# Pair-wise small products, paired powers and earlier ranks in an eight-phase transformer kernel

### What does this kernel compute?

```python
# block 2: seven routed experts (top 2) and one shared one; hidden 512
logits = x_flat @ router_w.T
top_vals, top_idx = jax.lax.top_k(logits, TOP_K)
top_w = jax.nn.softmax(top_vals, axis=-1)
...
mixed = jnp.einsum('end,ne->nd', routed_out, combine)
mixed = mixed + jnp.mean(shared_out, axis=0)

# block 4: layer norm, quantised linear, gelu, layer norm, quantised linear
def act_quant_fake(x):
    scale = 127.0 / jnp.clip(jnp.max(jnp.abs(x), axis=-1, keepdims=True), EPS, None)
    return jnp.clip(jnp.round(x * scale), -128.0, 127.0) / scale
...
h = layernorm(x, ln1_w, ln1_b)
h = bitlinear(h, w1, b1)
h = jax.nn.gelu(h, approximate=False)
h = layernorm(h, ln2_w, ln2_b)
out = bitlinear(h, w2, b2)

# block 6: eight experts, the best one only; hidden 256
logits = tokens @ Wr + br
probs = jax.nn.softmax(logits, axis=-1)
expert = jnp.argmax(probs, axis=-1)
```

### Which lines change?

In the quantised phase the row factors and `pack` are made right behind the scales, ahead of the statistics of the hidden rows, and `statistics` stands ahead of `hidden_shift`. Products with a per-partition scalar become `tensor_reduce` with multiplication over a pair or triple of neighbouring columns, of which the constant ones are written once. In the routing phases the statistics and the power are taken for two blocks at once (`PairNorm`); the copies that mark rows with their number go from GpSimd to VectorE; the one-hot rows of four tiles come from one broadcast compare; the memset of the blank rows is gone; the tables are made inside the last step. In the first routing phase ranks and places of a block are taken one step sooner. The diff, cut to its core:

```diff
+class PairNorm:
...
+    def statistics(self, dve, i, m):
+
+        x = self.res.x
+        after(dve, self.xhat_done, 2 * m)
+        waits_end(dve, self.res)
+        for t in range(2 * TB):
+            op = dve.bn_stats(self.stats[:, t, :], x[:, bass.ds(i * TB + t, 1), :].rearrange("p a d -> p (a d)"))
+        op.then_inc(self.stats_done, 1)
...
+    def power(self, pool, m):
+
+        pool.wait_ge(self.var_done, m + 1)
+        after(pool, self.xhat_done, 2 * m)
+        pool.tensor_tensor(self.rstd[:, :], self.var[:, :], self.res.minus_half[:, :], ALU.pow).then_inc(self.rstd_done, 1)
...
+    def normalise(self, dve, i, q, m, free_sem, free_count):
+
+        dve.wait_ge(self.rstd_done, m + 1)
+        after(dve, free_sem, free_count)
+        x, first = self.res.x, q % 2 * TB
+        for t in range(TB):
+            op = dve.tensor_scalar(self.xhat[:, q, t, 0:D], x[:, bass.ds(i * TB + t, 1), :].rearrange("p a d -> p (a d)"),
+                                   self.moments[:, first + t, 0:1], self.rstd[:, first + t:first + t + 1], ALU.subtract, ALU.mult)
...
     def blank_rows(self, pool):
 
         r = self.r
-        pool.memset(self.blanks[:, :, 0:D], 0.0)
         pool.tensor_scalar(destinations(self.blanks[:, :, D]), self.res.token[:, 0, 0:r.blanks], float(r.choices * N), None, ALU.add)\
            .then_inc(self.zeros_done, 1)
 
+    def mark(self, dve, i, q, h, rows):
+
+        k = self.r.choices
+        after(dve, self.scattered[q], self.scatters() * h)
+        waits_end(dve, self.res)
+        for c in range(k):
+            op = dve.tensor_copy(destinations(rows[:, c, q, :, D]), self.dest[:, c, tiles(i)])
+        op.then_inc(self.marked, 1)
+
     def choose(self, dve, i, best):
 
+        k = self.r.choices
         after(dve, self.picked_done, i)
-        for k in range(self.r.choices):
-            for t in range(TB):
-                op = dve.tensor_scalar(self.onehot[:, k, t, :], self.res.row("iota")[:, 0:8], best[:, t, k:k + 1], None, ALU.is_equal)
+        after(dve, self.rank_ps, i)
+        iota = self.res.row("iota")[:, 0:8].unsqueeze(1).to_broadcast([P, TB, 8])
+        for c in range(k):
+            chosen = best[:, :, c].unsqueeze(2).to_broadcast([P, TB, 8])
+            op = dve.tensor_tensor(self.onehot[:, c, :, :], iota, chosen, ALU.is_equal)
+        if k == 1:
+            op.then_inc(self.mask_done, 1)
+            return
         op.then_inc(self.onehot_done, 1)
         dve.wait_ge(self.onehot_done, i + 1)
-        after(dve, self.rank_ps, i)
-        if self.r.choices == 1:
-            op = dve.tensor_copy(self.mask[:, :, :], self.onehot[:, 0, :, :])
-        else:
-            op = dve.tensor_tensor(self.mask[:, :, :], self.onehot[:, 0, :, :], self.onehot[:, 1, :, :], ALU.add)
-        op.then_inc(self.mask_done, 1)
+        dve.tensor_tensor(self.mask[:, :, :], self.onehot[:, 0, :, :], self.onehot[:, 1, :, :], ALU.add).then_inc(self.mask_done, 1)
...
-    def scatter(self, pool, i, p, h, sources):
-
-        after(pool, self.scattered[p], self.scatters() * h)
-        waits_end(pool, self.res)
-        for c in range(self.r.choices):
-            op = pool.tensor_copy(destinations(sources[c][:, p, :, D]), self.dest[:, c, tiles(i)])
-        op.then_inc(self.marked, 1)
+    def scatter(self, pool, i, p, rows):
+
         pool.wait_ge(self.row_done, i + 1)
...
+    def count_tiles(self, dve):
+
+        r, e_n = self.r, self.r.experts
+        dve.wait_ge(self.next_done, NB)
+        dve.tensor_copy(self.pad_row[:, :], self.next_row[:, :]).then_inc(self.pad_row_done, 1)
...
-                if peeled(s) + 2 < NB:
-                    ln.power(pool, s + 2)
-                if isinstance(s, int) and s == NB - 2:
+                if peeled(s) + 2 < NB and q % 2 == 0:
+                    ln.power(pool, h * 2 + q // 2 + 1)
+                if isinstance(s, int) and s == NB - 1:
                     pool.wait_ge(split_done, 2 * E0)
                     dp.blank_rows(pool)
                 pool.wait_ge(twin_done, s + 1)
-                dp.scatter(pool, s, q, h, (ln.xhat, twin))
+                dp.scatter(pool, s, q, rows)
             ln.power(pool, 0)
-            ln.power(pool, 1)
             run_fours(pool, step, NB)
             for q in range(4):
...
             def step(s, q, h):
                 p, more = q % 2, peeled(s) + 1 < NB
                 gate_up(s, p, 0)
-                dp.ranks(pe, s, bank_k)
                 gate_up(s, p, 1)
                 if more:
                     prepare(s + 1, (q + 1) % 4)
...
                     route(s + 1)
                 gate_up(s, p, 3)
                 down_proj(s, 2)
+                if more:
+                    dp.ranks(pe, s + 1, bank_k)
                 down_proj(s, 3)
 
             prepare(0, 0)
...
                 n, p = peeled(s), q % 2
-                if n + 2 < NB:
-                    ln.statistics(dve, s + 2)
                 if 1 <= n <= 2 * R0:
                     split(h * 2 + (q - 1) // 2, (q + 1) % 2, s + 2)
                 hidden(s, 0)
-                dp.place(dve, s, q, bank_k)
+                if isinstance(s, int) and s == NB - 1:
+                    dp.count_tiles(dve)
                 hidden(s, 1)
+                if isinstance(s, int) and s == NB - 1:
+                    dp.make_tables(dve, spare[:, 0:512], spare[:, 512:1024])
                 if n + 2 < NB:
                     normalise(s + 2, (q + 2) % 4, h + (q >= 2))
+                if n + 3 < NB and q % 2 == 1:
+                    ln.statistics(dve, s + 3, h * 2 + q // 2 + 2)
                 if n + 1 < NB:
                     low(s + 1, 1 - p)
                 hidden(s, 2)
...
                 if n + 1 < NB:
                     shares(s + 1)
...
                 add_shared(s)
+                if n + 1 < NB:
+                    dp.place(dve, s + 1, (q + 1) % 4, bank_k)
...
+                if isinstance(s, int) and s == NB - 4:
+                    fill = w1_raw[:, :, :].rearrange("p e n -> p (e n)").rearrange("p (a d) -> p a d", d=D)
+                    act.activation(blanks[:, :, 0:D], fill[:, 0:routed.blanks, :], ACT.Copy).then_inc(blanks_done, 1)
...
                 dve.wait_ge(affine_done, i + 1)
                 dve.tensor_reduce(amax[:, :], y[:, p, :, :], AX_X, ALU.max, apply_absolute_value=True).then_inc(amax_done, 1)
                 dve.wait_ge(amax_done, i + 1)
-                dve.tensor_scalar(step1[:, :], amax[:, :], EPS, 1.0 / 127.0, ALU.max, ALU.mult).then_inc(step_done, 1)
+                after(dve, f1_done, i)
+                dve.tensor_scalar(step1[:, :, 0], amax[:, :], EPS, 1.0 / 127.0, ALU.max, ALU.mult).then_inc(step_done, 1)
                 dve.wait_ge(step_done, i + 1)
                 after(dve, round_done, i)
-                dve.reciprocal(qs[:, :], step1[:, :]).then_inc(qs_done, 1)
-
-            def row_factors(i, p):
-
+                dve.reciprocal(qs, step1[:, :, 0]).then_inc(qs_done, 1)
                 after(dve, gelu_done, (i - 1) * TB)
-                dve.tensor_scalar(f1_slot[:, p, :], step1[:, :], wmean[:, 0:1], None, ALU.mult).then_inc(f1_done, 1)
+                dve.tensor_reduce(f1_slot[:, p, :], step1[:, :, :], AX_X, ALU.mult).then_inc(f1_done, 1)
                 dve.wait_ge(qs_done, i + 1)
                 after(dve, qT_ps, i)
-                dve.tensor_scalar(pack[:, 0:64].rearrange("p (g n) -> p g n", g=2)[:, :, 0:TB], qs[:, :].unsqueeze(1).to_broadcast([P, 2, TB]),
-                                  wscale[:, 0:1], None, ALU.mult).then_inc(inv_hi_done, 1)
-                dve.wait_ge(inv_hi_done, i + 1)
-                dve.scalar_tensor_tensor(out=pack[:, 64:64 + TB], in0=qs[:, :], scalar=wscale[:, 0:1], in1=pack[:, 0:TB].bitcast(F32),
-                                         op0=ALU.mult, op1=ALU.subtract).then_inc(inv_lo_done, 1)
+                dve.tensor_reduce(pack[:, 0:64].rearrange("p (g n) -> p g n", g=2)[:, :, 0:TB],
+                                  inverse[:, :, 1:3].unsqueeze(1).to_broadcast([P, 2, TB, 2]), AX_X, ALU.mult).then_inc(inv_hi_done, 1)
+                dve.tensor_reduce(pack[:, TB:2 * TB].bitcast(F32), inverse[:, :, 0:2], AX_X, ALU.mult).then_inc(inv_hi_done, 1)
+                dve.wait_ge(inv_hi_done, 2 * i + 2)
+                dve.tensor_reduce(pack[:, 64:64 + TB].bitcast(F32), pack[:, 0:2 * TB].bitcast(F32).rearrange("p (k t) -> p t k", k=2), AX_X, ALU.add)\
+                   .then_inc(inv_lo_done, 1)
...
             def hidden_shift(s):
                 dve.wait_ge(hrstd_done, s + 1)
                 after(dve, norm_done, s * TB)
-                dve.scalar_tensor_tensor(out=shift_h[:, :], in0=moments_h[:, :, 0], scalar=-1.0, in1=rstd_h[:, :],
-                                         op0=ALU.mult, op1=ALU.mult).then_inc(shift_done, 1)
+                dve.tensor_reduce(shift_h[:, :], moments_h[:, :, 0:3], AX_X, ALU.mult).then_inc(shift_done, 1)
...
                 dve.wait_ge(hamax_done, s + 1)
```

(132 more changed lines are left out.)

50 lines of the change are left out of this document (25 added, 25 removed).

### What did one profiled run look like?

The page is one execution under the profiler, slowest core; times in us unless marked ns, Lnnn a source line. Parts: engine busy times, 40 slices in busy tenths (PEclk is TensorE's granted clock), DMA queues, the critical chain, the costliest instruction groups (busy, mean ns, idle before and its releaser), DMA issues. The chain is left out here.

```text
span 1958.9 us, 37406 instructions
## 1 busy us (share of the span) xinstructions
PE 1419.5 (72%) x9246; PEld 1162.6 (59%) x9247; DVE 1382.0 (71%) x4715; ACT 775.5 (40%) x1944; POOL 804.0 (41%) x938
## 2 busy tenths in 40 slices
PE   4999978885999999957734434477442785776886
PEld 3888767774999999935512222356432664444554
DVE  3888678884555555569878888678786554786786
ACT  2777633331333333312246656745221232233232
POOL 1122147775344444411167777611476565111110
PEclk9999989997999999979966666679655998787555
DMA  5111001114111111123200000022211222331001
GB/s 215 44 38 43 6 23 44 40 40 97 53 53 53 54 52 51 52 87 116 65 1 1 0 0 0 1 87 83 96 37 55 67 75 64 96 99 54 22 27 38
DMA packets 95261, 104.19 MB, mean 53 GB/s; under 512 B 12756, under 2 KB 70758, under 8 KB 94280
## 3 DMA queue, kind: packets, MB, share of 16 engines
q1 hardware_dynamic: 78512, 67.58, 11.7%
q0 software_dynamic: 12928, 26.60, 4.1%
q10 hardware_dynamic: 3736, 9.07, 1.3%
HBM read 69.66 MB, written 33.54 MB: 53 GB/s over the span
## 5 line engine op out<-in xcount | busy, mean ns | idle before, releaser
L1828 POOL DMA_INDIRECT routed_back<-i_result,i_dest x140 | 135.2, 966 | 208.4 <-ACT i_result L1921 185.0
L1954 DVE TENSOR_TENSOR i_hid<-i_silu,i_bank_u 128x512 f32<-128x512 f32 x140 | 96.4, 688 | 149.2 <-ACT i_silu L1916 149.2
L1916 ACT ACTIVATE i_silu<-i_bank_g 128x512 f32<-128x512 f32 x140 | 83.7, 598 | 139.5 <-PE i_bank_u L1879 139.5
L1890 PE MATMUL i_bank_y<-down_sb,i_hid 128*128 x1120 | 136.5, 275 | 0.4 <-issue 0.4
L1890 PEld LDWEIGHTS i_bank_y<-down_sb,i_hid 128*128 128x128 f32 x1120 | 130.4, 192 | 0.6 <-issue 0.6
L1879 PE MATMUL i_bank_g<-i_x_hi,i_mine 128*128 128x256 f32 x560 | 114.2, 296 | 2.2 <-DVE i_x_lo L1942 2.2
L1879 PE MATMUL i_bank_u<-i_x_hi,i_mine 128*128 128x256 f32 x560 | 107.6, 285 | 0.0
L2387 PE MATMUL h_bank_t<-h_ident,h_y 128*128 128x128 f16 x64 | 9.5, 300 | 131.4 <-issue 77.8
L1949 DVE CAST i_mine<-f_parts 128x2048 fp32r x70 | 85.8, 1226 | 10.0 <-PEq L1466 9.7
L1570 ACT ACTIVATE f_silu<-f_bank_g 128x512 f32<-128x512 f32 x64 | 38.2, 598 | 136.0 <-PE f_bank_u L1509 136.0
L1519 PE MATMUL f_bank_y<-down_sb,f_hid 128*128 128x128 f32 x512 | 71.3, 283 | 26.8 <-DVE f_hid L1652 26.4
(11 more groups left out here) (403 smaller groups left out, 4707.8 us busy)
## 6 DMA issues: line engine op xcount, KB each, us to landing
i_rows<-routed_rows_in SPq DMA_DIRECT2D x70, 129.0 KB
b_returned_y<-routed_back SPq DMA_DIRECT2D x32, 256.0 KB, 3.6
j_rows<-routed_rows_in SPq DMA_DIRECT2D x72, 64.5 KB
x_sb<-in_x SPq DMA_DIRECT2D x16, 256.0 KB, 2.7
a_ctxT<-in_ctxT SPq DMA_DIRECT2D x16, 256.0 KB, 2.8
b_ctxT<-in_ctxT SPq DMA_DIRECT2D x16, 256.0 KB, 2.8
c_ctxT<-in_ctxT SPq DMA_DIRECT2D x16, 256.0 KB, 2.8
c_ctx<-in_ctx SPq DMA_DIRECT2D x16, 256.0 KB, 2.8
```

Source lines behind the costliest of these rows:

```text
L1828: pool.indirect_dma_start(out=routed.back, out_offset=bass.IndirectOffsetOnAxis(ap=dest[:, q, a:a + 1], axis=0), in_=result[:, q % 2, a, : ...
L1890: op = pe.matmul(bank_y[p][:, bass.ts(a, D)], hid[:, p, c // 2, c % 2, bass.ts(a, P)], down[:, bass.ds(e, 1), c, :].rearrange("p a d -> p ...
L1916: act.activation(silu[:, k, :, :], bank_g[k][:, :].rearrange("p (a n) -> p a n", a=2), ACT.Silu).then_inc(silu_done, 1)
L1954: dve.tensor_tensor(hid[:, p, k, :, :], silu[:, k, :, :], bank_u[k][:, :].rearrange("p (a n) -> p a n", a=2), ALU.mult)\
```

### What were the times without the change?

| what | value |
|---|---|
| median of 3 runs | 1959.6 us (1958.77 to 1962.77) |
| the profiled execution, its own time | 1960.76 us |
| its span | 1958.9 us |
| TensorE busy | 1419.5 us (72%) |
| VectorE busy | 1382.0 us (71%) |
| ScalarE busy | 775.5 us (40%) |
| GpSimd busy | 804.0 us (41%) |

### What was predicted before the run?

No single engine was taken to bound the kernel; each phase has its own ring of waits. From 1959.6 us, 26 us (quantised), 10 us (first routing) and 13 us (second routing) came off: 1911, rounded to 1912 us, range 1890 to 1938 us.

### Did it help?

New time over old: 0.9727, so faster.

The changed kernel takes 1908.36 us (1906.13 to 1910.14, 4 runs) against 1961.18 us (1958.77 to 1966.36, 4 runs): ratio 0.9727, 95% interval 0.9702 to 0.9751, about 53 us less.

The account below looks back on a forecast made before the run.

Parts of the forecast that it names:

- 26 us for the quantised phase: Quantised phase: a step falls from 16.75 to an estimated 15.1 us, -1.6 us over 16 steps, -26 us.
- 23 us for the routing phases: Both routing phases with their ends: -6 and -4 us in the first, -10 and -3 us in the second.
- The late pack holds ScalarE up, and GpSimd behind it.: Quantised phase: ScalarE idles 4.80 us for transposes awaiting VectorE's pack, GpSimd 2.15 to 2.24 us; hidden rows start 2 us sooner.
- What stays is GpSimd's own work, 14.5 us a step, and 15.1 us are to be reached from 16.75 us.: Quantised phase: 16.75 us less GpSimd's 2.2 us idle leaves 14.5 us; 15.1 us a step taken as estimate.
- The long form of the small products goes.: Quantised phase: pair products drop the small products' long form, 0.94 us for a 128x4 operand.
- First routing phase, 0.4 us a step and 4 us at the end.: Broadcast compares and paired statistics free about 1 us, partly taken back: -6 us over 16 steps; earlier scatters and tables -4 us.
- Second routing phase, 0.6 us a step and 3 us at the end.: GpSimd sets the 7.0 us step; half a power, the mark and its gap go: -10 us over 16 steps, -3 us at end.

### Why was the prediction right, and where its terms were wrong?

The forecast of 1912 us (1890 to 1938 us; its terms add up to 1911 us) met 1908.36 us, but by terms that missed in opposite directions: 26 us for the quantised phase against 49.5 us in the traces, and 23 us for the routing phases against 6.6 us in the traces (4.8 + 1.8) and 6 to 12 us when they ran alone. That the sum came within 4 us is luck; the direction and the main mechanism, the late pack, are not.

The main cause of the measured outcome is the quantised phase, which fell from 298.8 to 249.3 us by two parts whose worth overlaps. With the routing changes alone the kernel took 1956.1 us (0.9954 of before); with the pair forms added in the old order 1938.3 us (0.9852); with the new order added and the former forms 1923.1 us (0.9787); with both 1908.4 us (0.9727). Taken from the ratios, of 1961 us, the forms are worth some 20 us alone, the order 33 us alone, and both together 45 us of the 53 us. The length of the quantised phase in the traces says the same: 296.9 us with the routing changes alone, 277.2 us with the forms added, 264.9 us with the order added, 249.3 us with both.

- *The late pack holds ScalarE up, and GpSimd behind it.* Right. ScalarE waited 38.6 us for the transposes in 120 us of the kernel before and not at all after; with the pair forms in the old order it still waited 29.2 us.
- *What stays is GpSimd's own work, 14.5 us a step, and 15.1 us are to be reached from 16.75 us.* The mechanism was right, GpSimd bounds the change, but this is the term that was mis-sized, at both of its ends. The 16.75 us were one step, and one of the shortest: the kernel before took 17.7 us on average. And the step reached is 13.9 us. I took one idle time of GpSimd (2.2 us before the power) from the step and overlooked the second one, for ScalarE's normalisation ahead of the affine of the hidden rows. In 120 us of the kernel before the two came to 18.4 and 9.7 us, 4.0 us a step, while a step there took 18.1 us on average: 14.1 us are left without them, an estimate that the kernel reached, with GpSimd busy for 116.6 of 120 us. From the first to the last of the sixteen powers the phase fell from 255.3 to 205.2 us.
- *The long form of the small products goes.* Right, and undervalued. A product of four columns written as `tensor_scalar` or `scalar_tensor_tensor` lasted to the end of the GpSimd instruction beside it, 0.8 to 1.3 us where that one had just begun, and 0.15 to 0.23 us where it fell between two of them; the pair form took 0.14 to 0.17 us on average in every kernel that had it. It was not the per-partition scalar that made it long: the shift, which multiplies by the constant -1, took 149 ns in one order and 992 ns in another. With the former forms the new order left VectorE 114.0 of 120 us busy, at 15.1 us a step. The Trainium skill, SBUF — State Buffer, section "SBUF: two separate sides", says that VectorE and GpSimd share a pair of ports by an exclusive lock, which whichever instruction starts first keeps for its whole length, and names as what takes it on VectorE's side the two-port modes, and two SBUF inputs against a GpSimd instruction that reads SBUF. The traces agree in the wait: with the pack early and the former forms, both pack products ended 0.02 us after the GpSimd instruction beside them. Which of the two started first they do not settle, as the recorded starts lie 0.01 to 0.02 us apart, the product's first. The Trainium skill, SBUF — State Buffer, section "Who interferes with whom", says that `tensor_reduce` never contends on trn2; here no mean of a pair form rose above 170 ns.
- *First routing phase, 0.4 us a step and 4 us at the end.* The mechanism was right and the sum half as large: 4.8 us instead of 10 us. TensorE's wait for the hidden tile fell from 26.4 to 7.7 us, but the hidden tiles only span 4.8 us less, and the first one starts 3.2 us later. A part was given back at the ranks, which were moved one step ahead: in 160 us of the loop TensorE waited 7.8 us for the one-hot mask, for which it had not waited before, while its wait for the hidden tile fell by 15.4 us. The 4 us at the end were there: from the last hidden tile to the loading of the first expert rows 13.1 us go by instead of 17.4 us. No run tried the parts of this phase alone.
- *Second routing phase, 0.6 us a step and 3 us at the end.* Wrong. GpSimd alone did not set the step: once relieved of the mark and of half the powers it waits 1.5 us on average for the row numbers, and a block takes 7.2 us where it took 7.3 us. Before, it had waited for them in four of eleven blocks already. So work taken off GpSimd turned into a wait; that the chain through VectorE's ranking runs as long as GpSimd did is read from these waits, and no run changed it alone. The phase with its expert loop gained 1.8 us instead of 13 us.

### What carries over to other kernels?

Read a step as the average of many: here the one step looked at took 16.75 us and the average 17.7 us. To find what an engine can reach, take all of its idle times out of a step, not only the one named by the wait looked at, and then ask whether the next engine's chain is shorter. Small VectorE instructions written as `tensor_scalar` or `scalar_tensor_tensor` lasted, beside a busy GpSimd, until its instruction ended (0.8 to 1.3 us where that one had just begun), and not their own length; written as a reduction over adjacent columns they kept their own (0.14 to 0.17 us). Try such a change of form together with the order: each hides part of the other's worth, and an order that looks bad with one form (25 us in the place of one statistics call) can be free with the other.

### What did the runs show of the hardware that I had not expected?

The same order of calls cost 25 us with one form and nothing with the other (1948.4 against 1923.1 us, and 1910.8 against 1908.4 us), because with the former forms it depends on the order which instructions of VectorE start beside a running GpSimd instruction. The shift of 128x4 took 149 ns in one order and 992 ns in the other, and the last addition of the residual, over 128x512, 0.69 and 1.50 us; the small products and this addition together took 1.8 us more, and the step was 2.0 us longer. In the second routing phase a power over 128x8 on GpSimd took 1.67 us where one over 128x4 took 1.06 us, so pairing two blocks saves 0.45 us and not a whole instruction.
